# Ten graph hops: deeper rotation of weight blocks, results transposed by the identity, casts and the last chunk moved

### What does this kernel compute?

```python
def _L0_gnn_ref(x, W, b, src, dst):          # D = 64, K = 10, ALPHA = 0.1
    h0 = x @ W + b
    deg_out = segment_sum(ones, src); deg_in = segment_sum(ones, dst)
    norm_src = where(deg_out > 0, rsqrt(maximum(deg_out, 1.0)), 0.0)[:, None]
    norm_dst = where(deg_in > 0, rsqrt(maximum(deg_in, 1.0)), 0.0)[:, None]
    h = h0
    for _ in range(K):
        msg = (h * norm_src)[src]
        agg = segment_sum(msg, dst)
        h = (1.0 - ALPHA) * (agg * norm_dst) + ALPHA * h0
    return h
h = maximum(layernorm(x), 0.0)
x = x + _L0_gnn_ref(h, L0_gnn_W, L0_gnn_b, src, dst)
```

### What does the change do?

Six weight blocks rotate in place of four, and three split buffers in place of two. Of the four casts that follow a copy of ScalarE, two are put behind the next copy. The turn back is `pe.transpose` against the identity, with the two halves left apart in PSUM, and VectorE adds them. The turn of a hop's last chunk (64 nodes) is issued after four matmuls of the next hop. `h0` is scaled once, so that one constant serves every hop. The wait ahead of the two large loads of the last hop is for the stores that they read. Waits on shared semaphores and the later stages' load counts are renumbered to suit.

```diff
+RING = 6
+RING_LOADS = -(-J1 // RING)
+SPLITS = 3
...
             def back(t, c):
...
-                    ins = pe.matmul(m.PB[6 + c % 2][0:k, i * D:(i + 1) * D], rt[c % 2][:, i * P:i * P + k], comb,
-                                    start=True, stop=True)
+                    ins = pe.transpose(m.PB[6 + c % 2][0:k, i * P:(i + 1) * P], rt[c % 2][:, i * P:i * P + k], m.ident[:, :])
...
                 for c in range(NDC):
                     for a in range(NCH):
+                        if c == 0 and a == GROUP and not first:
+                            back(t - 1, NDC - 1)
...
-                back(t, NDC - 1)
...
-            def high(pair, i):
-
-                act.wait_ge(w_landed[i % 4], pair * (16 * SUMMED // 4) + 16 * (i // 4 + 1))
-                if i % 2 == 0 and (not isinstance(pair, int) or pair or i >= 4):
-                    act.wait_ge(stored[i // 2 % 2], pair * (16 * SUMMED // 4) + 16 * (i // 4))
-                to = split[i // 2 % 2][:, 0, :, i % 2 * BW:(i % 2 + 1) * BW]
-                nc.scalar.copy(to, ring[i % 4].rearrange("p (a w) -> p a w", a=NCH)).then_inc(hi_done, 1)
+            def high(n):
+
+                g = n // 2
+                act.wait_ge(ring_landed[n % RING], 16 * (n // RING + 1))
+                if n % 2 == 0 and g >= SPLITS:
+                    act.wait_ge(stored[g % SPLITS], 16 * (g // SPLITS))
+                to = split[g % SPLITS][:, 0, :, n % 2 * BW:(n % 2 + 1) * BW]
+                nc.scalar.copy(to, ring[n % RING].rearrange("p (a w) -> p a w", a=NCH)).then_inc(hi_done, 1)
+
+            later = []
...
                     if t == HOPS - 1 and c in FIRST_AFTER:
                         first = FIRST_AFTER.index(c)
-                        act.wait_ge(stored[0], 16 * (J1 // 4 - 4))
-                        act.wait_ge(stored[1], 16 * (J1 // 4 - 4))
+                        for i in range(SPLITS):
+                            act.wait_ge(stored[i], 16 * stores_of(i, 2 * DC // BP))
                         load_chunk(act, m, halves, first, first, m.first_landed[first])
                     at = {NDC - 1: SUMMING - 1, SUMMING - 1: NDC - 1}.get(c, c)
-                    for i in blocks_after(k, at, summed_in(pair)):
-                        high(pair, i)
+                    blocks = [pair * SUMMED + i for i in blocks_after(k, at, summed_in(pair))]
+                    for n in later + blocks[0:2]:
+                        high(n)
+                    later[:] = blocks[2:4]
...
-            with sp.Fori(1, J1 // 4) as g:
...
+            for n in range(RING):
+                sp.dma_start(ring[n], aw[n, :, :]).then_inc(ring_landed[n], 16)
+            for g in range(J1 // 2):
+                sp.wait_ge(lo_done, 2 * g + 2)
+                sp.dma_start(halves[g, :, :], flat(g % SPLITS)).then_inc(stored[g % SPLITS], 16)
+                for n in range(2 * g, 2 * g + 2):
+                    if n + RING < J1:
+                        sp.wait_ge(reduced, n + 1)
+                        sp.dma_start(ring[n % RING], aw[n + RING, :, :]).then_inc(ring_landed[n % RING], 16)
...
+                    chain(dve.scalar_tensor_tensor(tc, ps[:, :, 1, :], 1.0 / LO, k0[0:rows, a, :], ALU.mult, ALU.add))
+                    chain(dve.tensor_tensor(tc, tc, ps[:, :, 0, :], ALU.add))
...
-                        chain(dve.tensor_tensor(tc, ps, sp_(c1s), ALU.mult))
-                        chain(dve.tensor_tensor(tc, tc, hs0[0:rows, a, :], ALU.add))
-                        chain(dve.tensor_copy(zn[0:rows, a, 0, :], tc))
-                        chain(dve.tensor_tensor(tc, tc, zn[0:rows, a, 0, :], ALU.subtract))
-                        dve.tensor_scalar(zn[0:rows, a, 1, :], tc, LO, None, ALU.mult).then_inc(mixed, 1)
+                        chain(dve.tensor_tensor(tc, tc, sp_(c1s), ALU.mult))
+                        chain(dve.tensor_scalar(zn[0:rows, a, 0, :], tc, 1.0 / LO, None, ALU.mult))
+                        dve.scalar_tensor_tensor(zn[0:rows, a, 1, :], zn[0:rows, a, 0, :], -LO, tc, ALU.mult, ALU.add).then_inc(mixed, 1)
```

More of the change, by code:

```diff
@@ L139, in __init__ @@
         self.max_in, self.max_out = sem("max_in"), sem("max_out")
+        self.x_landed, self.rows_stored = sem("x_landed"), sem("rows_stored")
         self.landed_g = [sem(f"landed_g{i}") for i in range(R)]
@@ L682, in stage_layer0_start @@
         ones16 = small(2).bitcast(F16)
-        comb = small(3)
         buf = [m.work2[0:D, i * DC:(i + 1) * DC] for i in range(2)]
@@ L689, in stage_layer0_start @@
         mean, var, din, dout, c1s, c1n, ns = (cols[:, i, :] for i in range(7))
+        root = mean
         gm = cols[:, 7, 0:1]; gall = cols[:, 7, 1:2]; ginv = cols[:, 7, 2:3]; gback = cols[:, 7, 3:4]
-        s_in = sem("l0_in"); s_one = sem("l0_one"); s_var = sem("l0_var"); s_std = sem("l0_std")
+        s_in = m.x_landed; s_one = sem("l0_one"); s_var = sem("l0_var"); s_std = sem("l0_std")
         s_rows = sem("l0_rows"); s_deg = sem("l0_deg");
@@ L736, in _ @@
             nc.scalar.sqrt(ns, ns).then_inc(s_nstd, 1)
-            nc.scalar.sqrt(c1n, c1n).then_inc(s_nstd, 1)
+            nc.scalar.sqrt(root, root).then_inc(s_nstd, 1)
         @block.gpsimd
@@ L746, in _ @@
             chain = m.dve_step.on(dve)
+            dve.memset(small(3)[:, 0:1], 1.0)
             dve.memset(ones16, 1.0).then_inc(s_one, 1)
-            dve.tensor_copy(comb[0:D, :], m.ident[0:D, 0:D])
-            chain(dve.tensor_scalar(comb[D:P, :], m.ident[D:P, D:P], 1.0 / LO, None, ALU.mult))
             dve.wait_ge(s_in, 48)
@@ L785, in _ @@
             chain(dve.tensor_scalar(ns, dout, 1.0, None, ALU.max))
-            dve.tensor_scalar(c1n, din, 1.0, None, ALU.max).then_inc(s_nvar, 1)
+            dve.tensor_scalar(root, din, 1.0, None, ALU.max).then_inc(s_nvar, 1)
             dve.wait_ge(s_nstd, 2)
             chain(dve.reciprocal(ns, ns))
-            chain(dve.reciprocal(c1n, c1n))
-            chain(dve.scalar_tensor_tensor(ns, dout, 0.0, ns, ALU.is_gt, ALU.mult))
-            chain(dve.scalar_tensor_tensor(c1n, din, 0.0, c1n, ALU.is_gt, ALU.mult))
+            chain(dve.reciprocal(c1n, root))
             chain(dve.tensor_scalar(c1n, c1n, 1.0 - ALPHA, None, ALU.mult))
-            chain(dve.tensor_tensor(c1s, c1n, ns, ALU.mult))
+            chain(dve.scalar_tensor_tensor(c1s, c1n, LO, ns, ALU.mult, ALU.mult))
             chain(dve.tensor_tensor(hs, h0, spread(ns, D), ALU.mult))
@@ L800, in _ @@
             chain(dve.memset(zb[:, NCH - 1, :, :], 0.0))
-            chain(dve.tensor_scalar(h0, h0, ALPHA, None, ALU.mult))
-            chain(dve.tensor_scalar(hs, hs, ALPHA, None, ALU.mult))
+            chain(dve.scalar_tensor_tensor(h0, h0, ALPHA / (1.0 - ALPHA), spread(root, D), ALU.mult, ALU.mult))
 BP = 2 * BW
@@ L842, in stage_layer0_hops @@
         z = [m.zbuf(0), m.zbuf(1)]
-        comb = m.small(3)
-        h0, hs0 = m.node(1), m.node(2)
+        k0 = m.node(1)
         behind = 3 * NCH * D
@@ L847, in stage_layer0_hops @@
         behind += GROUP * D
-        split = [m.work[:, behind + i * 2 * BCOL:behind + (i + 1) * 2 * BCOL].bitcast(F16).rearrange("p (s a c) -> p s a c", s=2, a=NCH) for i in range(2)]
+        spare = 2 * NCH * D
+        split = [m.work[:, at:at + 2 * BCOL].bitcast(F16).rearrange("p (s a c) -> p s a c", s=2, a=NCH)
+                 for at in (behind, behind + 2 * BCOL, spare + 2 * BCOL)]
         xs = m.node(0)
@@ L853, in stage_layer0_hops @@
         ring = [m.work2[:, free + i * BCOL:free + (i + 1) * BCOL] for i in range(3)] + [m.work2[:, 2 * DC:2 * DC + BCOL]]
+        ring += [m.work[:, spare + i * BCOL:spare + (i + 1) * BCOL] for i in range(2)]
         part = [m.work2[:, free + 3 * BCOL:free + 3 * BCOL + P], m.smalls[:, 0:P]]
-        one = m.small(2)[:, 0:1]
+        one = m.small(3)[:, 0:1]
         deg = m.colsN[:, 2, :]
@@ L861, in stage_layer0_hops @@
         s_dve = sem("hop_dve")
-        s_x = sem("hop_x")
-        w_landed = m.w_landed
+        s_x = m.x_landed
+        ring_landed = m.w_landed + [sem(f"hop_ring{i}") for i in range(4, RING)]
         hi_done = sem("hop_hi")
         lo_done = sem("hop_lo")
-        stored = [sem(f"hop_stored{i}") for i in range(2)]
-        s_one = sem("hop_one")
+        stored = [sem(f"hop_stored{i}") for i in range(SPLITS)]
         reduced = sem("hop_reduced")
@@ L870, in stage_layer0_hops @@
         deg_taken = sem("hop_deg_taken")
-        summed_in = lambda pair: SUMMED_LAST if isinstance(pair, int) and pair == NPAIRS - 1 else SUMMED
+        summed_in = lambda pair: SUMMED_LAST if pair == NPAIRS - 1 else SUMMED
+        stores_of = lambda i, groups: len(range(i, groups, SPLITS))
         block = ctx.enter_context(nc.Block())
@@ L908, in hop @@
                         degrees(pair, DEGREES_AT.index(at), pair == 0)
-                back(t, NDC - 1)
-            pe.wait_ge(s_one, 1)
             hop(0, 0, 0, True)
@@ L918, in _ @@
             hop(HOPS - 1, 1, NPAIRS - 1)
+            back(HOPS - 1, NDC - 1)
         @block.scalar
         def _(act):
```

(54 more changed lines are left out.)

### What did one profiled run look like?

How to read it: one execution, slowest core, us unless ns; L and a number is a source line. 1 busy time by engine, 2 the same in 40 slices (tenths; PEclk the granted TensorE clock), 3 DMA queues, 4 the chain that set the end, 5 groups by cost and what they waited for, 6 DMA issues and landing times. The chain is left out here.

```text
span 3174.7 us, 71147 instructions
## 1 busy us (share of the span) xinstructions
PE 2736.6 (86%) x18837; PEld 1836.6 (58%) x18837; DVE 2285.4 (72%) x6904; ACT 1621.8 (51%) x4717; POOL 1526.0 (48%) x1572
## 2 busy tenths in 40 slices
PE   2777777799998499759999999999968999999998
PEld 1566665355554244437777777777854555555456
DVE  5999998566665322658888888888877777767662
ACT  1688888033332000025666665566655666656566
POOL 2133121044443000057777777777107777777770
PEclk6999999899999799869999999999978999999995
DMA  1122222056667755543443434343205555544440
GB/s 38 71 92 89 88 90 95 11 192 202 207 201 256 265 237 236 237 108 87 89 88 86 87 87 87 86 92 84 56 14 130 129 126 131 131 118 123 118 108 13
DMA packets 447868, 379.79 MB, mean 120 GB/s; under 512 B 174248, under 2 KB 385800, under 8 KB 447528
## 3 DMA queue, kind: packets, MB, share of 16 engines
q1 hardware_dynamic: 398104, 318.26, 32.6%
q0 software_dynamic: 39872, 42.55, 6.6%
q10 hardware_dynamic: 9552, 14.75, 1.3%
HBM read 288.32 MB, written 87.03 MB: 118 GB/s over the span
## 5 line engine op out<-in xcount | busy, mean ns | idle before, releaser
L1594 POOL DMA_INDIRECT big<-row_table,src x678 | 649.1, 957 | 207.4 <-issue 164.1
L2082 POOL DMA_INDIRECT big<-message_table,src x542 | 555.0, 1024 | 229.2 <-issue 156.1
L2121 PE MATMUL banks<-big 128*128 128x512 f16 x1650 | 425.5, 380 | 23.2 <-DVE big L2214 14.5
L2214 DVE TENSOR_SCALAR big<-big 128x2048 f16<-128x2048 f16 (+2 forms) x396 | 420.0, 1061 | 0.6 <-DMA big<-shifted_keys 0.3
L507 PE MATMUL banks<-work 128*128 128x226 f16 x1197 | 312.4, 261 | 104.8 <-ACT banks L538 43.8
L899 PE MATMUL banks<-big,work 128*128 128x512 f16 (+1 forms) x1750 | 347.8, 357 | 17.0 <-DVE work L1041 17.0
L964 POOL TENSOR_TENSOR work<-work 128x400 f16<-128x400 f32 x196 | 180.2, 945 | 273.7 <-DVE work L1033 213.9
L508 PE MATMUL banks<-work 128*128 128x200 f16 x1197 | 300.6, 251 | 0.0
L1637 PE MATMUL banks<-big 97*128 x902 | 299.5, 414 | 0.1
L509 PE MATMUL banks<-work 128*128 128x200 f16 x1197 | 298.6, 249 | 0.0
L450 POOL COPY work<-work 128x100 f16<-128x100 f16 x120 | 103.2, 867 | 364.1 <-DVE work L473 345.0
(11 more groups left out here) (373 smaller groups left out, 6264.1 us busy)
## 6 DMA issues: line engine op xcount, KB each, us to landing
big<-weights_halves SPq DMA_DIRECT2D x10, 6400.0 KB, 24.1
big<-shifted_keys SPq DMA_DIRECT2D x66, 640.0 KB
weights_dense<-work SPq DMA_DIRECT2D x196, 200.0 KB, 1.9
work<-weights_dense SPq DMA_DIRECT2D x196, 200.0 KB, 2.7
weights_halves<-work SPq DMA_DIRECT2D x98, 400.0 KB, 2.8
big<-q_table SPq DMA_DIRECT2D x451, 64.0 KB
big<-in_ef SPq DMA_DIRECT2D x403, 64.0 KB
big<-in_ea SPq DMA_DIRECT2D x403, 32.0 KB
```

The lines of the kernel that those rows point to most:

```text
L1594: po.indirect_dma_start(rows[:, t % RT, s, 0:D], None, x_t.rearrange("a p c -> (a p) c"), bass.IndirectOffsetOnAxis(ap=m.src2[:, s, t:t + ...
L2082: po.indirect_dma_start(G[n % R][:, s, :], None, g_t.rearrange("a p c -> (a p) c"), bass.IndirectOffsetOnAxis(ap=m.src2[:, s, t:t + 1], ax ...
L2121: pe.matmul(psH[q % 2], table[:, a, :, :].rearrange("p s d -> p (s d)"), hot[:, 2 * TE * a:2 * TE * (a + 1)], start=(a == 0), stop=(a == N ...
L2214: dve.tensor_scalar(hot[:, 2 * TE * a:2 * TE * (a + n)], key[q % 2][:, 0:n, :], place[:, BATCHES.index((a, n)):BATCHES.index((a, n)) + 1], ...
```

### How long did it take before?

| what | value |
|---|---|
| time, median of 3 runs | 3171.59 us (3167.34 to 3190.34) |
| the profiled execution's own time | 3176.52 us |
| its span | 3174.7 us |
| PE busy | 2736.6 us (86%) |
| DVE busy | 2285.4 us (72%) |
| ACT busy | 1621.8 us (51%) |
| POOL busy | 1526.0 us (48%) |
| the ten hops, first to last matmul | 620 to 1046 us |

### What did the forecast say?

The prediction took TensorE to bound the hops. Its terms, 17 us for the turn, 18 for waits, 5 for the last chunk's turn and 1 for scaling, summed to 41 us saved: 3131 us, range 3114 to 3152.

### Did it help?

Run time went down by 1.5%.

The changed kernel takes 3131.41 us in the median (3116.63 to 3135.9, four runs), the kernel before 3174.7 us (3167.34 to 3190.34, four runs, three of which are those of the table above). The ratio is 0.9846, 95% interval 0.9818 to 0.9873: faster by 1.5%. The quotient of the two medians, 0.9864, lies inside that interval. The profiled execution has a span of 3134.1 us.

A forecast was written before the change was run, and what follows sets the result against it.

The forecast's parts named there:

- What bounds the hops: In the hops: TensorE bounds them, a destination chunk being 5.56 us of matmuls; the other engines have slack.
- The turn: Turn back after each destination chunk: four f32 transposes save about 0.28 us a chunk, about 17 us over 60 chunks.
- The waits for the copy: Hops before the last: TensorE's waits for ScalarE nearly all gone with late casts and six blocks, 7 us.
- The last hop's stall: Last hop: the 8.11 us wait for ScalarE's copy nearly all gone, 8 us, plus 3 us of slower clock.
- VectorE's work: VectorE's mix in the hops: two operations of about 455 ns add some 0.25 us a chunk, lying beside the matmuls.
- The hop's end: Turn of each hop's last chunk: no longer waits (0.36 us a hop) and is shorter (0.30), about 5 us.
- The work ahead of the hops: Scaling ahead of the hops: gives about 1 us.

### Why was the prediction right, and which of its steps were not?

The time was forecast as 3131 us and is 3131.41. The total was right by luck: two of its terms were too small, one did not come at all, and a cost put at nothing came beside them.

**What bounds the hops.** TensorE was named as the bound, and it is: it is busy for 292.1 of the 299.8 us of eight hops in the changed kernel. **The main cause of the gain is twofold: transposes in place of f32 matmuls for the turn, and weight blocks that arrive early enough for ScalarE's copy never to be late in those hops.** With the turn by matmul put back, and VectorE's mix with it, eight hops took 313.83 us instead of 299.83, and the kernel 3157.53 us instead of 3131.41. With four blocks, two split buffers and the casts together put back, eight hops took 319.06 us and the kernel 3157.96. The kernel before has the long turn and that rotation and takes 331.55 us for the eight hops, so the turn is worth 12.5 to 14.0 us and the rotation 17.7 to 19.2; between the kernels of the smaller figures the mix and the place of the last turn differ too.

**The turn was under-sized: 17 us forecast, 24 found.** The step took four f32 transposes of another stage, which delay the next matmul by 0.55 us, as the price. Here they take 0.44 us against 0.84 before, so 0.40 us for each of 60 turns. In the stage used as a yardstick the transposes start 0.11 us apart too (1358.73, 1358.84, 1358.95); but 0.14 us pass before the second, and 0.20 between the last and the f32 matmul behind it, where in the changed kernel the f16 matmul follows after 0.11. The 0.55 us hold the price of that place, not only of the transposes. The Trainium skill, "TensorE: Matmul & The Clock Gate", section Terms, calls the transpose mode four times faster for f32. The trace agrees: 512 columns in 0.44 us against 256 in 0.84 us, 3.8 times.

**The waits for the copy were under-sized: 7 us forecast in the hops before the last; eight hops alone lost 9.9, and 3.3 more to the clock.** The step read TensorE's matmul row, which shows 5.5 us in eight hops. A matmul of 512 columns is drawn 0.38 us long though the next one starts 0.22 us after it, so a short wait disappears under that tail. The row of the weight loads shows 13.9 us, which is too much: a weight load that is 0.16 us late costs nothing while the matmuls ahead of it still run. The starts of the matmuls settle it. From the kernel before, a chunk without a wait, and one with a wait that the matmul row does not show:

```profile
678.40 5.56 PE L899 MATMUL banks<-big,work 128*128 128x512 f16 x25
683.79 1.00 PE L883 MATMUL banks<-work 128*128 128x64 f32 x8
...
684.83 5.56 PE L899 MATMUL banks<-big,work 128*128 128x512 f16 x25
690.40 1.10 PE L883 MATMUL banks<-work 128*128 128x64 f32 x8
```

Without a wait the turn starts 5.39 us after a chunk's first matmul, here 5.57. Over eight hops 16 turns come late by 8.3 us in all, and each of the 16 then takes 0.94 us instead of 0.84, 1.6 us more. The changed kernel has no such turn. One wait, at the end of the first hop, also brought the slower clock:

```profile
660.45 1.10 PE L883 MATMUL banks<-work 128*128 128x64 f32 x8 [1.86 <-ACT work L935]
661.39 1.41 PE L899 MATMUL banks<-big,work 128*128 128x64 f16 x25
662.61 1.95 PE L883 MATMUL banks<-work 128*128 128x64 f32 x8
```

The granted clock was 0.50 from 662 to 668 us, and the instructions behind the wait took 3.3 us more than the same ones in later hops; 661.39 to 704.40 us is at 0.92 before, and the second hop of the changed kernel at 1.00. The term was credited to depth and late casts together; depth alone does it, since with all casts behind the same copy eight hops took 299.85 us.

**The last hop's stall was to go, 11 us; it did not.** This step failed. TensorE stood 8.11 us before and 5.40 + 3.29 us after, and the clock fell as before: with the slower instructions the stall cost 11.5 us before and 11.3 after. Six blocks are not enough to ride out a load of 6400 KB: blocks loaded in this hop of the changed kernel take a median of 10.4 us to land, and ScalarE and VectorE both wait for them. The last hop is 3.3 us shorter, of which six turns make 2.4. With the load moved to the hop's end alone the last hop took 36.55 us instead of 47.8, which shows the cause; the kernel then took 3139.66 us, and its trace shows ScalarE's later work waiting behind its transfers.

**VectorE's work "lies beside the matmuls": not at the hop's start.** This cost was put at nothing. Three mixes in a row end 4.6 us into the next hop (768.82 to 773.39), the sums of four blocks follow, and the degree's product, placed after the first chunk of every second hop, waits for them: 1.7 us each time by the matmuls' starts, 7.0 in four hops, where 2.4 were before. The longer mix is the smaller part of this. It grew by 0.11 us a chunk (five operations of 1.86 us in all, 1.74 before), not by the 0.25 that were forecast, and the product starts 8.85 us after the start of the hop's last chunk (767.62 to 776.47) where it was 8.57 (950.74 to 959.31). The rest, 0.9 us, is TensorE arriving sooner at a place where VectorE sets the pace.

**The hop's end, 5 us forecast, about 3 found.** In eight hops the last chunk's turn is 1.0 us shorter and its wait 1.6. With the last turn at the end alone eight hops were 3.4 us longer, and part of that only moves between this wait and the one for the sums. The work ahead of the hops is 1.1 us shorter, as forecast.

Over eight hops, by the starts of TensorE's instructions: 20.6 us for the turns, 1.0 for the products of the degrees, 9.9 for the copy, 3.3 for the clock and 1.6 for the wait ahead of the last turn, less 4.6 for the sums: 31.8 of the 31.7 us measured. The undone parts add up to more than the whole, 14.0 + 19.2 + 3.4 us, because each makes another's wait shorter or longer.

Open: no run parts the number of weight blocks from that of split buffers, and the new wait ahead of the two large loads and the scaling of `h0` were not undone alone. The two variants that undo a main part are 26 us slower than the changed kernel in the medians, while their profiled executions, each the fastest of its kernel's runs, show 18 and 24 us up to the next layer; that of the changed kernel is the slowest of its four. The runs of one kernel spread by 14 to 24 us, and where the slower ones lose it no trace shows.

### What carries over to other kernels?

When the result of an f32 matmul against an identity-like matrix only moves or adds columns, transpose it and add on an engine with slack; but follow that engine's chain to the place where the next stage first asks for it. Read a wait of TensorE from the starts of its matmuls: here the matmul rows showed 5.5 us, the weight-load rows 13.9, and the starts 8.3. When a price is taken from another stage, look at what stands before and behind it there. When one engine copies for the critical engine and also serves a stream, make sure that a block that has not landed can't stand ahead of a copy: depth did it here, and late casts did about half of it (10.5 of 19.2 us) with less memory. The large load in the last hop was paid for either way here, in the stream it delays or in the queue of the engine that issues it; before moving such a load, look at what that engine does next.

### What did the runs show of the hardware?

- Four f32 transposes of 128x128 pass in 0.44 us at a granted clock of 1.00 (2.4 GHz), eight f32 passes of 64 columns in 0.84 us. The clock stayed at 1.00 through eight hops with them.
- After TensorE had stood 2.52 us, four transposes took 1.12 instead of 0.60 us and the 25 matmuls behind them 6.58 instead of 5.56 us, at a granted clock of 0.50 (1.2 GHz) from 806 to 808 us. After it had stood 1.86 us in the kernel before, the granted clock was 0.50 from 662 to 668 us.
- The 19 transfers that ScalarE issues for the next layer hold it for 27.75 us in the changed kernel, while large loads are under way, and for 45 us where it had issued two loads of 6400 KB just before. The Trainium skill, "DMA: Bandwidth & Descriptors", section "Issuing engines are not separate DMA queues", says that transfers from any engine run on the same 16 DMA engines; the trace agrees, as ScalarE's load delays the blocks that SyncE loads. The same section calls the sequencer's time to initiate a transfer usually small relative to the transfer itself. Here two issues took 29.83 us, and the measurement decides.
